# Second attention: scores and causal rows of two heads issued alternately, the values of a set in two halves

**Profiler page.** How to read it: one execution, slowest core, us unless ns; L and a number is a source line. 1 busy time by engine, 2 the same in 40 slices (tenths; PEclk the granted TensorE clock), 3 DMA queues, 4 the chain that set the end, 5 groups by cost and what they waited for, 6 DMA issues and landing times.

```text
span 983.6 us, 24453 instructions
## 1 busy us (share of the span) xinstructions
PE 831.2 (85%) x9844; PEld 492.9 (50%) x9844; DVE 729.3 (74%) x1142; ACT 635.2 (65%) x1208; POOL 113.8 (12%) x203
## 2 busy tenths in 40 slices
PE   3878788999878888866799888888988889888897
PEld 2545466666655555533334444444444444445554
DVE  6778566666767777677958888888888888814764
ACT  7974445555527876632257777877787777875665
POOL 2213500000003232010000000000000000001220
PEclk9999889899989999997558999999999999999999
DMA  6000000000200000002000000000000000000001
GB/s 214 1 1 1 1 2 2 0 0 0 87 2 2 1 1 0 1 11 54 2 1 19 19 19 19 19 18 19 19 19 19 19 19 2 3 2 2 21 22 43
DMA packets 16009, 17.28 MB, mean 18 GB/s; under 512 B 5360, under 2 KB 12016, under 8 KB 15920
## 3 DMA queue, kind: packets, MB, share of 16 engines
q1 hardware_dynamic: 15920, 16.01, 5.8%
HBM read 7.35 MB, written 2.10 MB: 10 GB/s over the span
## 4 chain that ended last, share of the span: by engine, by line
PE 54%; DVE 26%; ACT 11%; issue 5%; POOL 1%; DMA 1%; DVEq 0%; SPq 0%; ACTq 0%; POOLq 0%
PE C L695 13%; DVE NMP L1404 9%; PE C L679 7%; PE B L497 6%; PE C L483 4%; ACT work L1105 4%; PE A L774 4%; PE C L630 3%; DVE work L1297 3%; DVE bn L1252 3%; DVE X L1286 2%; ACT KT L1105 2%; PE C L826 2%; PE C L846 2%; DVE NM L1479 1%
## 5 line engine op out<-in xcount | busy, mean ns | idle before, releaser
L1105 ACT ACTIVATE work<-C 128x512 f32<-128x512 f32 (+1 forms) x428 | 209.7, 559 | 90.5 <-PE C L679 90.4
L1404 DVE TENSOR_REDUCE NMP<-B 128x2 f32<-128x1024 f32 (+4 forms) x160 | 177.8, 1111 | 30.7 <-PE B L661 30.7
L1404 DVE TENSOR_REDUCE NMP<-A 128x2 f32<-128x1024 f32 (+4 forms) x160 | 177.7, 1111 | 20.3 <-PE A L661 19.7
L679 PE MATMUL C<-KA 32*128 32x128 f16 (+3 forms) x1152 | 167.0, 282 | 17.5 <-ACT work L1105 10.8
L679 PEld LDWEIGHTS C<-KA 32*128 32x128 f16 x1152 | 71.2, 94 | 132.5 <-ACT work L1105 81.2
L1105 ACT ACTIVATE KT<-C 128x512 f32<-128x512 f32 (+1 forms) x212 | 105.3, 557 | 33.4 <-PE C L679 33.3
L695 PE MATMUL C<-work,VG 128*32 128x128 f32 (+3 forms) x1536 | 111.1, 403 | 8.1 <-ACT OT L1092 6.3
L483 PE MATMUL C<-work,up_w 128*128 128x512 f16 x416 | 109.2, 384 | 6.6 <-DVE up_w L1674 4.7
L497 PE MATMUL B<-down_w,work 128*128 128x256 f16 x640 | 83.3, 273 | 27.4 <-DVE work L1297 26.6
L497 PEld LDWEIGHTS B<-down_w,work 128*128 128x128 f16 x640 | 59.7, 98 | 59.1 <-DVE work L1297 35.9
L1297 DVE TENSOR_TENSOR work<-work 128x512 f16<-128x512 f32 x80 | 63.2, 805 | 31.6 <-ACT work L1017 31.6
(11 more groups left out here) (223 smaller groups left out, 1449.0 us busy)
## 6 DMA issues: line engine op xcount, KB each, us to landing
KA<-QA SPq DMA_DIRECT2D x48, 64.0 KB
KA<-QA SPq DMA_DIRECT2D x96, 32.0 KB
X<-x SPq DMA_DIRECT2D x4, 512.0 KB, 8.3
out<-X SPq DMA_DIRECT2D x4, 512.0 KB, 2.9
QA<-fc SPq DMA_DIRECT2D x1, 1024.0 KB, 5.0
QA<-down SPq DMA_DIRECT2D x1, 1024.0 KB, 7.5
KA<-NMT SPq DMA_DIRECT2D x64, 2.0 KB
VS<-qkv SPq DMA_DIRECT2D x1, 768.0 KB, 9.6
```

The lines of the kernel that those rows point to most:

```text
L679: mm = pe.matmul(C[:, o:o + w], keys_of(h, b, kt * P, P), queries_of(h, b, qh * BANK + q, w), start=(n == 0 and SETS[x] not in DIAGONAL), ...
L1105: nc.scalar.activation(PR1[n % 3][:, h * BANK:h * BANK + w], C[:, st % 3 * BANK:st % 3 * BANK + w], ACT.Exp, scale=float(HD1) ** -0.5).the ...
L1404: nc.vector.tensor_reduce(dst, src, AX_X, ALU.max, negate=True).then_inc(s["slot_free"], 1)
```

**Starting point.**

- median of 3 runs: 988.27 us (988.0 to 992.6)
- profiled execution, its own time: 985.28 us
- span of its trace: 983.6 us
- TensorE (PE) busy: 831.2 us, 85%
- VectorE (DVE) busy: 729.3 us, 74%
- ScalarE (ACT) busy: 635.2 us, 65%
- GpSimd (POOL) busy: 113.8 us, 12%
- chain that ended last, by engine: PE 54%, DVE 26%, ACT 11%, issue 5%

**Reference program.**

```python
# here: x is (2, 1024, 256); 32 query heads of width 8, 8 key/value heads, each used by 4 query heads
att = jnp.einsum('bhqd,bhkd->bhqk', q, k) / math.sqrt(HD)
att = jnp.where(mask[None, None, :, :], -jnp.inf, att)      # mask: keys later than the query
att = jax.nn.softmax(att, axis=-1)
y = jnp.einsum('bhqk,bhkd->bhqd', att, v)
return y.transpose(0, 2, 1, 3).reshape(bsz, seqlen, NH * HD) @ wo
```

**Patch.** The scores of a set are now issued for heads 0 and 1 together, then for 2 and 3, each causal row and each piece first for one head of the pair and then for the other. A pair waits until the exponential two scores before its first one is done. The values of the set two back are issued in two halves, one behind each pair; a set of a single piece is cut in two at half its columns. A unit of maxima follows each half.

```diff
+def portions(x):
+
+    if len(SETS[x]) == 1:
+        kt, q, w = SETS[x][0]
+        return [(kt, q, w // 2, 0)], [(kt, q + w // 2, w // 2, w // 2)]
+    o, parts = 0, []
+    for kt, q, w in SETS[x]:
+        parts.append((kt, q, w, o))
+        o += w
+    return parts[:len(parts) // 2], parts[len(parts) // 2:]
...
-                    if st > 2:
-                        pe.wait_ge(s["p_ready"], k["p_ready"] + st - 2)
-                    o, qh = st % 3 * BANK, int(x >= HALF0)
+                    if first > 1:
+                        pe.wait_ge(s["p_ready"], k["p_ready"] + first - 1)
+                    at, qh = [(first + h) % 3 * BANK for h in range(2)], int(x >= HALF0)
                     if SETS[x] in DIAGONAL:
                         for g in range(GT):
-                            later(C[:, :], o, h, g, past_rows, past_queries)
+                            for h in range(2):
+                                later(C[:, :], at[h], 2 * pair + h, g, past_rows, past_queries)
+                    o = 0
                     for n, (kt, q, w) in enumerate(SETS[x]):
-                        mm = pe.matmul(C[:, o:o + w], keys_of(h, b, kt * P, P), queries_of(h, b, qh * BANK + q, w),
-                                       start=(n == 0 and SETS[x] not in DIAGONAL), stop=True, skip_group_check=True)
+                        for h in range(2):
+                            mm = pe.matmul(C[:, at[h] + o:at[h] + o + w], keys_of(2 * pair + h, b, kt * P, P),
+                                           queries_of(2 * pair + h, b, qh * BANK + q, w),
+                                           start=(n == 0 and SETS[x] not in DIAGONAL), stop=True, skip_group_check=True)
+                            if n + 1 == len(SETS[x]):
+                                mm.then_inc(s["st_ready"], 1)
...
-                        for h in range(HPG):
-                            if h == 2 and i * NSET + x > 1:
-                                values(i * NSET + x - 2)
-                            score(i, x, h)
-                            while n < min(ITERS * UNITS, (i + 1) * UNITS + due(x, h)):
+                        for pair in range(2):
+                            scores(i, x, pair)
+                            if i * NSET + x > 1:
+                                values(i * NSET + x - 2, pair)
+                            while n < min(ITERS * UNITS, (i + 1) * UNITS + due(x, 3 * pair)):
                                 maximum(n)
                                 n += 1
-                            if i and (x, h) == TURN:
+                            if i and (x, 3 * pair) == TURN:
                                 turn(i - 1)
```

More of the change, by code:

```diff
@@ L665, in maximum, with scores @@
                     mm.then_inc(s["slot_full"], 1)
-                def score(i, x, h):
-                    st, b = (i * NSET + x) * HPG + h, i % BUFS
-                    if x == 0 and h == 0:
+                def scores(i, x, pair):
+                    first, b = (i * NSET + x) * HPG + 2 * pair, i % BUFS
+                    if x == 0 and pair == 0:
                         pe.wait_ge(m_in[b], maxima_landed(i))
-                    if st > 2:
-                        pe.wait_ge(s["p_ready"], k["p_ready"] + st - 2)
-                    o, qh = st % 3 * BANK, int(x >= HALF0)
+                    if first > 1:
+                        pe.wait_ge(s["p_ready"], k["p_ready"] + first - 1)
+                    at, qh = [(first + h) % 3 * BANK for h in range(2)], int(x >= HALF0)
@@ L681, in score, with values @@
                         o += w
-                    mm.then_inc(s["st_ready"], 1)
-                def values(n):
+                def values(n, half):
                     i, x = divmod(n, NSET)
[L687 to L693, removed]
+                    if half == 0:
+                        if x == 0:
+                            pe.wait_ge(s["v_ready"], k["v_ready"] + i + 1)
+                        if x in (0, HALF0):
+                            pe.wait_ge(s["o_out"], k["o_out"] + 2 * i + (x > 0))
+                        pe.wait_ge(s["p_ready"], k["p_ready"] + HPG * (n + 1))
+                    for m, (kt, q, w, o) in enumerate(portions(x)[half]):
@@ L697, in values @@
                                            PR1[n % 3][:, h * BANK + o:h * BANK + o + w],
-                                           start=(x in (0, HALF0) and m == 0), stop=True,
+                                           start=(x in (0, HALF0) and half == 0 and m == 0), stop=True,
                                            skip_group_check=True, tile_position=(0, 32 * h))
-                        o += w
-                    mm.then_inc(s["pv_done"], 1)
+                    if half == 1:
+                        mm.then_inc(s["pv_done"], 1)
                 def first_batch(x):
@@ L755, in att @@
                             first_batch(x)
-                values(ITERS * NSET - 2)
-                values(ITERS * NSET - 1)
+                for half in range(2):
+                    values(ITERS * NSET - 2, half)
+                for half in range(2):
+                    values(ITERS * NSET - 1, half)
                 turn(ITERS - 1)
```

**Estimate beforehand.** VectorE was the next floor, allowing at most 2.8 us an iteration from faster TensorE work. Some 1.6 us an iteration, less 0.5 for the wait, left 1.1 us times 16 iterations, about 18 us: 970 us, range 949 to 994.

**Effect.** Slower: a run takes 5.9% more time than it did.

The changed kernel takes 1048.99 us (1044.11 to 1050.32, 4 runs) against 990.28 us of the kernel before on the same chip: the ratio is 1.0587, with a 95% interval of 1.0549 to 1.0624. It is 5.9% slower. The profiled execution took 1044.11 us, with a span of 1042.4 us.

The account below looks back on a forecast made before the run.

Parts of the forecast that it names:

- TensorE ends the chain in the diagonal sets: Second attention, two of ten sets an iteration: causal rows and score pieces, 2.16 us for four heads, taken as ending the chain.
- 0.22 + 0.22 us: Diagonal sets: a pair's causal rows and score pieces, alternated between two heads, should need this in place of 1.08 us.
- a diagonal set gains 1.25 us: Second attention: alternating causal rows and scores within both pairs was to save about 1.25 us per diagonal set.
- The overlap with the maxima is lost: Diagonal sets: maxima and the next pair's scores use the same array rows, giving back about 0.2 us at each pair.
- in full sets loss and gain cancel: Full sets: the lost overlap with maxima and the gain of alternating heads were to cancel.
- Splitting the values: Values issued in two halves: adds instructions, but no time was counted for them.
- a pair waits for two banks: Scores: a pair needs two free banks of three, so ScalarE holds one exponential; 0.5 us an iteration taken off.
- the rival named for the other side: Two-bank wait locks TensorE and ScalarE, 0.1 us or more at 320 pairs, 32 us, about 1002 us; chance of slower 0.21.

**Why the prediction was wrong.**

The forecast was 970 us, and the kernel takes 1048.99 us, up from 990.28.

The main cause is the place of the maxima. The change put each unit of maxima behind half of the values, where it had stood between two scores. With that one loop put back ahead of the values, and all else as changed, the kernel takes 961.93 us, 87 us less. The move did two things. The maxima no longer run beside the scores of the other two heads: at the full clock an iteration takes 25.16 us, and 23.89 us with the loop put back. And TensorE's clock stays at 1.2 GHz until about 654 us, where it rises at about 500 us with the loop put back and at 522 us in the kernel before. At that level an iteration takes 41.6 us, and 56.6 of the 58.8 us between the traces before and after are there by the fourth turn, at 659 us. Twenty full-array matmuls ahead of the pass, which change no work of the attention, bring the clock up for good at about 544 us and the changed kernel to 1000.82 us; that shows the clock as the larger part of the loss.

Step by step:

- TensorE ends the chain in the diagonal sets, a pair's causal rows and scores will take 0.22 + 0.22 us, and a diagonal set gains 1.25 us, said the forecast. The two times came true: the chain shows 0.22 and 0.22 us. The gain failed. The 1.08 us that were counted for two heads already held a unit of maxima; with its maxima this round goes from 1.08 to 0.77 us, 0.31 us less, where 0.64 less 0.2 was counted. In the whole iteration pairing was to save 2.0 us (2.5 in the diagonal sets, less 0.5 for the wait). Added to the split alone, with the maxima between scores and values, it makes an iteration 0.55 us longer (23.34 to 23.89); added where the maxima stand behind the values, it makes it 0.31 us shorter (25.47 to 25.16).
- The overlap with the maxima is lost, it said, and that costs 0.2 us at each of four pairs, 0.8 us; in full sets loss and gain cancel. Right in kind and counted too low. Moving the maxima behind the values costs 1.27 us an iteration with pairs (23.89 to 25.16) and 2.13 us without them (23.34 to 25.47).
- Splitting the values was counted at no time. Wrong, and the other way: the split alone takes the kernel to 954.41 us, 3.5% faster, and an iteration from 25.05 to 23.34 us. VectorE's maxima then stand on the chain in runs of 8 us; that TensorE's shorter blocks of values feed VectorE and ScalarE more evenly is a likely reason, not a tested one. The gain of the change was in the part that was passed over, and the loss of overlap and the pairing ate it: 25.16 us an iteration is just what it had been, 25.05.
- That a pair waits for two banks was to cost 0.5 us an iteration. No run has this wait by itself. In the changed kernel TensorE stands idle ahead of scores for an exponential for 2.0 us in ten iterations, 0.2 us each, so the rival named for the other side, 32 us from this wait, was not the way in which the time ended there. With the maxima ahead of the values ScalarE's exponentials make up 36.5% of the chain of an iteration, against 7.2% with the split alone; that points to pairs tying TensorE closer to ScalarE there.
- The clock was not considered at all. The forecast read only 550 to 850 us, where it is 1.00; between 480 and 522 us the kernel before runs its second pass at 0.50, and a change of order there decides how long that lasts. This term, put at nothing, is the larger part of the miss.

The Trainium skill bears on both halves. Its page "TensorE: Matmul & The Clock Gate", in Part 3 on packing small matmuls, says that matmuls placed in different 32x32 tiles of the array run concurrently; for different bands of 32 rows the traces agree: in the kernel with the split alone two scores and two maxima of 512 and 384 columns start within 0.09 us. In Part 1 the same page says that the clock is low by default and that activity releases it. Here it stayed low while the records show TensorE busy for 50.00 of 50 us, so a full row of busy records does not tell that the clock will rise.

What stays open: what the clock answers to. The two kernels with the maxima behind the values differ, with a rise at about 654 us with pairs and 540 us without, and no run explains that difference. With the values in one piece and pairs as changed the clock fell again in mid-pass, and the runs spread from 1053.57 to 1117.99 us. Open too is why pairing saves so little over a whole iteration, and whether maxima of the other two heads, behind the values, would have kept the overlap.

**What to carry to other kernels.**

Here matmuls in different bands of rows ran side by side where they were neighbours in program order, and no longer with a block of values between them. So before a loop is moved, list which bands stand next to each other in the old and the new order; here one loop behind the values in place of ahead of them cost 87 us. Read the granted clock at the start of the stage as well as in its steady part: where it has to rise first, an order with less side-by-side work left it low for four iterations here. And when a change has several parts, price each by itself: here the part that looked like mere bookkeeping, the split of the values, held the whole gain of 3.5%. Where a piece is priced from the chain, look for work of other loops inside it: the 1.08 us of two heads held a unit of maxima too.

**What the runs showed of the hardware.**

- TensorE's clock stayed at 1.2 GHz from about 460 to 654 us, though from 500 us the records show it busy without a gap; an iteration took 41.6 us there and 25.16 us at 2.4 GHz, a factor of 1.65.
- Twenty matmuls of 128 rows by 512 columns raised the clock at about 486 us, during the burst; it was back at 0.50 within 8 us, in a stretch (490 to 494 us) in which TensorE's records were busy for 2.99 of 4 us, stayed there while they were busy for 4.00 of 4, and came up for good at about 544 us.
- The same burst in the kernel before also raised the clock and lost it again, from 495 to 504 us, and was worth nothing that can be measured: 0.9983 (0.9964 to 1.0001).
